# Staging of batch 1 moved into the first cross turn, the last batch's cross output in two parts, and the second norm's normalisation on VectorE

## What was changed

Batch 1's four first-half stagings leave the second fill turn and go into slots 2 to 11 of turn 0, which gets a plan of its own with batch 1's self attention later (slots 12 to 42 in place of 1 to 31). For batch 1 VectorE instead of GpSimd multiplies the cosines by the amplitudes, as for batch 0. For the last batch, reciprocals, difference and squares of heads 0 to 11 run in slots 52 to 57 of turn 7, their RMS factors in slot 61; the last four heads follow after the end of turn 7. Feature block 0 is transposed ahead of the last quad's output. In the last batch the block's output is merged in one operation per token block, with statistics between, and `x2T` is copied by ScalarE. In every batch the second norm's normalisation moves from GpSimd to VectorE, one slot later.

```diff
-            SPLIT1_EARLY=each(39, 2), T1_EARLY=each(41, 2))
-PLANS = {FIRST_TURN: ALONE, FIRST_TURN + 1: FILL}
+            SPLIT1_EARLY={}, T1_EARLY={})
+SECOND = Plan(SPLIT1_FIRST={2: 0, 4: 1, 7: 2, 9: 3}, T1_FIRST={4: 0, 7: 1, 9: 2, 11: 3}, SELF_START=(12, 17, 30, 35),
+              SPLIT1_LATE={18: 0, 20: 1, 22: 2, 24: 3}, T1_LATE=each(22, 2), ATT1_AT=44, WO1_AT=(45, 46), STATS1_AT=46,
+              NORM1_AT=47, X1_AT=48, X1T_AT=49, Q2_EARLY={50: 0, 53: 1}, V1=(43, 44))
+PLANS = {FIRST_TURN: ALONE, FIRST_TURN + 1: FILL, 0: SECOND}
 ...
-                    STATS3_AT=44, NORM3_AT=46)
+                    STATS3_AT=44, NORM3_AT=46, PART_AT=52)
+PLANS[B] = Plan(ATT2_FIRST=2)
+PART, REST = (0, 12), (12, H)
 ...
             def rotate(b, a):
 ...
-                if not b.exact and b.n == 0:
+                if not b.exact and b.n < 2:
 ...
                         if T.n < B - 1:
                             layer_norm_rstd(T, 2)
-                            normalise(T, 2, "x2")
 ...
-                        rms(T)
+                        (rest_rms if T.n == B - 1 else rms)(T)
+                    if X is not None and X.n == B - 1 and n == at.PART_AT + 9:
+                        part_rms(X)
+                    if T is not None and n == at.ATT2_FIRST:
+                        to_sbuf(T, "attT2", "attT2_sb", att_T, [0])
                     if T is not None and n == at.ATT2_AT:
-                        to_sbuf(T, "attT2", "attT2_sb", att_T)
+                        to_sbuf(T, "attT2", "attT2_sb", att_T, [1] if T.n == B - 1 else range(DC))
                     if T is not None and T.n == B - 1 and n == at.NORM2_AT:
                         last_rstd(T, 2)
+                    if T is not None and T.n == B - 1 and n == at.X2T_AT:
+                        to_sbuf(T, "x2T", "x2T_sb", att_T)
                     if T is not None and T.n == B - 1 and n == at.NORM3_AT:
 ...
+            def reciprocals_of(b, heads):
+                lo, hi = heads
+                wait(dve, b, "o2_sb", hi // 2 - 1)
+                v.reciprocal(rden2[:, :, lo:hi].rearrange("p a h j -> p a (h j)"), o2[:, :, 2 * lo:2 * hi, DH]
+                             ).then_inc(sem["rden2"], 1)
+                if heads is REST:
+                    wait_rest(dve, b, "rden2")
+                else:
+                    wait(dve, b, "rden2")
+                r = rden2[:, :, lo:hi]
+                v.tensor_tensor(r, r, lam_w[:, lo:hi].unsqueeze(1).broadcast_to((P, TB, hi - lo, 2)), ALU.mult
+                                ).then_inc(sem["rden2_lam"], 1)
+
+            ...
+            def difference_of(b, heads):
+                lo, hi = heads
+                if heads is REST:
+                    wait_rest(dve, b, "rden2_lam")
+                else:
+                    wait(dve, b, "rden2_lam")
+                num = o2[:, :, 2 * lo:2 * hi, 0:DH]
+                v.tensor_tensor(num, num, rden2[:, :, lo:hi].rearrange("p a h j -> p a (h j)").unsqueeze(3)
+                                .broadcast_to((P, TB, 2 * (hi - lo), DH)), ALU.mult).then_inc(sem["o2_norm"], 1)
+                if heads is REST:
+                    wait_rest(dve, b, "o2_norm")
+                else:
+                    wait(dve, b, "o2_norm")
+                both = o2[:].rearrange("p a (h j) c -> p a h j c", j=2)[:, :, lo:hi]
+                v.tensor_tensor(by_head(att2[:], lo, hi), both[:, :, :, 0, 0:DH], both[:, :, :, 1, 0:DH], ALU.add
+                                ).then_inc(sem["o2_diff"], 1)
 ...
+            def part_squares(b):
+
+                wait(dve, b, "o2_diff")
+                a4 = by_head(att2[:], *PART)
+                v.tensor_tensor(by_head(squares_sb, *PART), a4, a4, ALU.mult).then_inc(sem["o2_sq"], 1)
+                wait(dve, b, "o2_sq")
+                v.tensor_reduce(ms2[:, :, 0:PART[1]], by_head(squares_sb, *PART), AX.X, ALU.add).then_inc(sem["o2_ms"], 1)
+
+            def part_norm(b):
+                a4 = by_head(att2[:], *PART)
+                wait(dve, b, "rms_r")
+                v.tensor_tensor(a4, a4, ms2[:, :, 0:PART[1]].unsqueeze(3).broadcast_to((P, TB, PART[1], DH)), ALU.mult
+                                ).then_inc(sem["att2"], 1)
+
+            def rest_squares(b):
+                wait_rest(dve, b, "o2_diff")
+                a4 = by_head(att2[:], *REST)
+                v.tensor_tensor(by_head(squares_sb, *REST), a4, a4, ALU.mult).then_inc(sem["o2_sq"], 1)
+                wait_rest(dve, b, "o2_sq")
+                v.tensor_reduce(ms2[:, :, REST[0]:H], by_head(squares_sb, *REST), AX.X, ALU.add).then_inc(sem["o2_ms"], 1)
 ...
+            def last_kept(b):
+
+                wait(dve, b, "keep")
+                for a in range(TB):
+                    v.tensor_scalar(y[:, a, :], y[:, a, :], keep[:, a:a + 1], None, ALU.mult).then_inc(sem["h_gs"], 1)
+
+            def last_output(b):
+                g4 = g_t.rearrange("p c (e d) -> p (c e) d", d=D)
+                for a in range(TB):
+                    wait(dve, b, "h_g", a // 2)
+                    wait(dve, b, "h_gs", a)
+                    v.scalar_tensor_tensor(y[:, a, :], g4[:, a, :], sel[:, a:a + 1], y[:, a, :], ALU.mult, ALU.add
+                                           ).then_inc(sem["y3"], 1)
+                    if a:
+                        layer_norm_block(b, y, ("y3", a - 1), 3, a - 1)
+                layer_norm_block(b, y, ("y3", TB - 1), 3, TB - 1)
+                layer_norm_aggr(b, 3)
 ...
+                    if T is not None and T.n == B - 1 and n == 0:
+                        part_norm(T)
 ...
+                        if T.n == B - 1:
+                            for a in (2 * at.WO2_AT.index(n), 2 * at.WO2_AT.index(n) + 1):
+                                layer_norm_block(T, y, ("y2", a // 2), 2, a)
 ...
+                    if T is not None and T.n == B - 1 and n == at.LAST_BACK:
+                        reciprocals_of(T, REST)
+                        difference_of(T, REST)
+                        rest_squares(T)
+                        check_cross(T, REST)
+                    if T is not None and T.n < B - 1 and n == at.LAST_BACK:
                         cross_reciprocals(T)
 ...
+                    if X is not None and X.n == B - 1 and n == at.PART_AT:
+                        reciprocals_of(X, PART)
+                    if X is not None and X.n == B - 1 and n == at.PART_AT + 1:
+                        difference_of(X, PART)
+                    if X is not None and X.n == B - 1 and n == at.PART_AT + 3:
+                        part_squares(X)
+                    if X is not None and X.n == B - 1 and n == at.PART_AT + 5:
+                        check_cross(X, PART)
+                    if T is not None and n == (at.NORM2_AT if T.n == B - 1 else at.NORM2_AT + 1):
+                        normalise_here(T, 2, "x2")
 ...
+                    if T is not None and T.n == B - 1 and n == at.SELECT_AT:
+                        last_kept(T)
+                        last_output(T)
+                    if T is not None and T.n < B - 1 and n in at.OUT_AT:
 ...
+                    if T is not None and n == at.ATT2_FIRST:
+                        wait(pe, T, "att2")
+                        token_to_feature(T, "attT2", att2, [0])
                     if T is not None and n == at.ATT2_AT:
-                        wait(pe, T, "att2")
-                        token_to_feature(T, "attT2", att2)
+                        if T.n == B - 1:
+                            wait_rest(pe, T, "att2")
+                        else:
+                            wait(pe, T, "att2")
+                        token_to_feature(T, "attT2", att2, [1] if T.n == B - 1 else range(DC))
                     if T is not None and n == at.X2T_AT:
```

More of the change, by code:

```diff
@@ L66 @@
     K2_FIRST: dict = field(default_factory=dict)
+    SPLIT1_FIRST: dict = field(default_factory=dict)
+    T1_FIRST: dict = field(default_factory=dict)
     V2_FIRST: int = -1
@@ L79 @@
     LAST_BACK: int = 3
+    PART_AT: int = -9
+    ATT2_FIRST: int = -1
     MEAN_AT: int = 7
@@ L137, in slot_uses @@
                  ("A", ("kT1", 1, at.T1_LATE[n]), [("k1_stacked", TB + at.T1_LATE[n])])]
+    if n in at.T1_FIRST:
+        uses += [("A", ("qT1", 0, at.T1_FIRST[n]), [("q1_stacked", at.T1_FIRST[n])]),
+                 ("A", ("kT1", 0, at.T1_FIRST[n]), [("k1_stacked", at.T1_FIRST[n])])]
     if n in at.T1_EARLY:
@@ L146, in slot_uses @@
         uses += [("A", ("o1T", at.SELF_BACK[n]), [("att1", at.SELF_BACK[n])])]
+    if n == at.ATT2_FIRST:
+        uses += [("T", ("attT2", 0), [("attT2_sb", 0)])]
     if n == at.ATT2_AT:
-        uses += [("T", ("attT2", c), [("attT2_sb", c)]) for c in range(DC)]
+        uses += [("T", ("attT2", c), [("attT2_sb", c)]) for c in range(1 if at.ATT2_FIRST >= 0 else 0, DC)]
     if n == at.X2T_AT:
@@ L202, in slot_jobs @@
         jobs += [("A", ("q2", 0, at.Q2_EARLY[n]))]
+    if n in at.SPLIT1_FIRST:
+        jobs += [("A", (name, 0, at.SPLIT1_FIRST[n])) for name in ("qT1", "kT1")]
```

(97 more changed lines are left out.)

18 lines of the change are left out of this document (6 added, 12 removed).

## The computation

```python
# self attention: amplitude and phase, causal softmax, 16 heads of 16 features
q_amp = softplus(x @ Wq_amp.T); q_phi = pi * tanh(x @ Wq_phi.T)      # k alike
q_amp = q_amp / sqrt(mean(q_amp * q_amp) + eps)                      # per head
scores = (q_cos @ k_cos.T + q_sin @ k_sin.T) / 4 * exp(score_log_scale)
x = layernorm(x + (softmax(causal(scores)) @ v) @ Wo.T)
# cross attention: two softmaxes per head, their difference, RMS norm per head
attn = softmax(q1 @ k1.T / 4 + mask) - lam * softmax(q2 @ k2.T / 4 + mask)
out = attn @ v
out = out / sqrt(mean(out * out) + eps) * rms_scale * (1 - LAMBDA_INIT)
x = layernorm(x + out @ W_o)
# the best 384 of 512 tokens by x @ w_router go through the block
ff = x; ff[top_idx] = gelu(x[top_idx] @ w_block)
x = layernorm(x + ff)
```

## The kernel as it stood

| what | before |
|---|---|
| median of three, us | 1421.99 |
| the profiled execution's own time, us | 1423.33 |
| span of its profile, us | 1422.1 |
| TensorE busy | 1180.3 us, 83% |
| VectorE busy | 900.1 us, 63% |
| ScalarE busy | 901.4 us, 63% |
| GpSimd busy | 439.7 us, 31% |
| exponentials of the cross attention (line 846) | 512 of 1025 ns |
| first and last of them start at | 149.3 and 1371.4 us |
| normalisation on GpSimd (line 733) | 56 of 1332 ns |
| normalisation on VectorE, last batch (line 1257) | 8 of 407 ns |
| TensorE waiting for the normalised rows (tile y) | 10.1 us in 6 waits |
| one staging on VectorE, undisturbed (lines 1122 to 1133, 1049) | 2.6 us |
| sixteen fp16 transposes of one staging (line 1593) | 1.89 us |
| turn 7, 1281 to 1373 us, TensorE busy | 78.5 us |
| final stage T alone, 1373 to 1416 us, TensorE clock | 0.72 |

### Profiler output for the unedited kernel

The page is one execution under the profiler, slowest core; times in us unless marked ns, Lnnn a source line. Parts: engine busy times, 40 slices in busy tenths (PEclk is TensorE's granted clock), DMA queues, the critical chain, the costliest instruction groups (busy, mean ns, idle before and its releaser), DMA issues.

```text
span 1422.1 us, 21411 instructions
## 1 busy us (share of the span) xinstructions
PE 1180.3 (83%) x7586; PEld 496.3 (35%) x7586; DVE 900.1 (63%) x2359; ACT 901.4 (63%) x1023; POOL 439.7 (31%) x506
## 2 busy tenths in 40 slices
PE   6684889888998888889898889988888888989764
PEld 3342333334343343424333243433434243323212
DVE  4728455767567665657566675677666576646655
ACT  5452676685766856676666857568566766666651
POOL 5235113422253222612245122532226122300120
PEclk9797899999999999999999999999999999999886
DMA  6103465565747654485636657476554756688710
GB/s 179 40 1 89 101 177 151 142 181 130 178 127 163 167 152 142 119 202 132 165 110 148 195 127 184 132 159 170 142 148 126 180 139 163 186 207 240 263 46 17
DMA packets 104897, 206.87 MB, mean 145 GB/s; under 512 B 10385, under 2 KB 66321, under 8 KB 104785
## 3 DMA queue, kind: packets, MB, share of 16 engines
q1 hardware_dynamic: 103696, 201.51, 54.6%
q0 software_dynamic: 1088, 3.93, 0.7%
HBM read 184.43 MB, written 20.97 MB: 144 GB/s over the span
## 4 chain that ended last, share of the span: by engine, by line
PE 51%; DVE 22%; ACT 9%; issue 7%; DMA 6%; POOL 3%; SPq 1%; DVEq 0%; ACTq 0%
PE psM L1582 18%; PE psO L1740 10%; PE psM L1593 7%; PE psS L1719 5%; PE psM L1653 5%; ACT ex L846 3%; PE psO L1701 3%; DMA mask_t<-mask_dram 3%; PE psS L1686 3%; ACT ex L838 2%; DMA scratch<-stag 2%; DVE mask_t L1022 2%; POOL y L733 2%; DVE stag L1126 2%; DVE stag L1122 1%
## 5 line engine op out<-in xcount | busy, mean ns | idle before, releaser
L846 ACT ACTIVATE ex<-psS 128x1024 f32<-128x1024 f32 x512 | 507.7, 1025 | 283.8 <-PE psS L1719 282.4
L1740 PE MATMUL psO<-ex,vals 128*17 128x512 f32 x2048 | 279.6, 618 | 17.4 <-issue 8.3
L707 POOL TENSOR_SCALAR_AFFINE_SELECT ex<-ex 128x256 f32<-128x256 f32 (+1 forms) x224 | 111.5, 512 | 513.8 <-ACT ex L838 513.5
L1719 PE MATMUL psS<-q_st,k_st 64*128 64x512 f16 x1024 | 196.7, 396 | 39.0 <-ACT ex L846 37.0
L1022 DVE SCALAR_TENSOR_TENSOR mask_t<-mask_t 128x512 f32<-128x512 f32 x236 | 167.7, 713 | 58.3 <-DMA mask_t<-mask_dram 58.1
L838 ACT ACTIVATE ex<-psS 128x1024 f32<-128x1024 f32 x160 | 162.6, 1023 | 5.1 <-PE psS L1686 4.9
L1719 PEld LDWEIGHTS psS<-q_st,k_st 64*128 64x128 f16 x1024 | 46.3, 93 | 294.4 <-ACT ex L846 150.3
L1593 PE MATMUL psM<-ident,stag 128*128 128x128 f16 x1024 | 79.7, 230 | 64.3 <-DVE stag L1130 29.6
L1145 DVE CAST stag<-psM 128x512 f16<-128x512 f32 x64 | 44.2, 690 | 139.6 <-PE psM L1653 139.6
L1686 PE MATMUL psS<-q_st,k_st 128*128 128x384 f16 (+3 forms) x512 | 98.9, 308 | 24.6 <-ACT ex L838 16.6
L919 ACT ACTIVATE k_st<-psM 128x1024 f16<-128x1024 f16 x64 | 66.0, 1031 | 69.8 <-PE psM L1593 69.0
(11 more groups left out here) (145 smaller groups left out, 1782.7 us busy)
## 6 DMA issues: line engine op xcount, KB each, us to landing
mask_t<-mask_dram SPq DMA_DIRECT2D x236, 512.0 KB, 4.9
scratch<-stag SPq DMA_DIRECT2D x64, 256.0 KB, 3.1
k_st<-scratch SPq DMA_DIRECT2D x128, 128.0 KB, 6.2
q_st<-scratch SPq DMA_DIRECT2D x128, 128.0 KB, 4.0
q_st<-mask_dram SPq DMA_DIRECT2D x10, 512.0 KB, 7.3
k_st<-mask_dram SPq DMA_DIRECT2D x10, 512.0 KB, 6.7
xT<-xT_dram SPq DMA_DIRECT2D x8, 512.0 KB, 7.1
ctxT<-ctxT_dram SPq DMA_DIRECT2D x8, 512.0 KB, 4.7
```

The costliest lines, as they stand in the source:

```text
L707: nc.gpsimd.affine_select(out=view, in_=view, compare_op=ALU.is_ge, fill=0.0, base=0, pattern=[[0, view.shape[1]], [1, P]], channel_multip ...
L846: nc.scalar.activation(ex2(g), pair(b, 2, g)[:, :], ACT.Exp, scale=DH ** -0.5).then_inc(sem["exps2"], 1)
L1719: i = mm(pair(b, 2, n)[:, j * BANK:(j + 1) * BANK], k_st[rows, h, kb * P:(kb + 1) * P], q_st[rows, h, :], start=True, stop=True)
L1740: ins = mm(psO[cross_side(b, q)][32 * stream:32 * stream + VW, :], vals2[:, kb, 2 * q + hh, :], ex2(2 * i + hh)[:, j * BANK:(j + 1) * BANK ...
```

## Timing with the edit

New time over old: 0.9946, so faster.

The change makes the kernel a little faster: 1414.58 us (median of four runs, 1412.34 to 1416.21) against 1422.36 us before (1421.43 to 1423.16). The ratio is 0.9946, with a 95% interval of 0.9928 to 0.9964. That is 7.8 us, where 17.5 us were forecast, and the time lies outside the forecast's range of 1397 to 1413 us.

A forecast was written before the change was run, and what follows sets the result against it. VectorE was taken to bound the fill's end, TensorE the turns, and one dependent VectorE, TensorE and ScalarE chain the end. Staging move, end and second norm: 1422 - 4 - 10.5 - 3 = 1404.5 us, range 1397 to 1413.

The forecast's parts named there:

- The second norm: Normalisation moved to VectorE, 1.6 us against 5.3 on GpSimd; TensorE's 10.1 us of waits mostly go: minus 3 us.
- The fill: Before turn 0: without the four stagings the first exponential starts near 135 us, 14.5 us earlier; net of turn 0, minus 4.
- Turn 0: Takes the stagings at 8 us and batch 1's first norm at 3 us; VectorE and ScalarE have room.
- the stagings: In turn 0: sixteen transposes each, 7.6 us of TensorE in all, 8 us at the turn's present efficiency.
- batch 1's first norm: In turn 0: squeezed into slots 44 to 49 behind GpSimd's rotation, 3 us added.
- The end: The dependent chain after turn 7 on VectorE, TensorE and ScalarE, shortened by the last batch's new order: minus 10.5 us together.
- Reciprocals, difference and squares: After turn 7: VectorE's work from 1375.55 to 1385.48 us, with a quarter left, needs about 3.5 us: minus 6.5.
- Four of the eight transposes ahead of the last heads: After turn 7: one block's transposes go ahead, minus 1 us.
- Statistics between the halves of the projection: After turn 7: statistics run during the projection and save 0.7 us.
- The merge of the block's output with its statistics: Final chain: merged output and interleaved statistics cut 1407.72 to 1412.55 us to about 2 us, minus 2.8.
- Turn 7: Extra exponent work in slot 61 costs 0.5 us.
- The strongest way to end slower: Tight turn 0 stalls TensorE 12 us more, VectorE releases banks late, 2 us in seven turns: about 1428 us; slower 0.02.

## Looking back

### Why the prediction was wrong

**The main cause.** The measured 7.8 us come from the last batch's new order: with that part alone in the kernel the ratio was 0.9950 (0.9931 to 0.9968), 7.1 us, and with the whole change 0.9946 (0.9928 to 0.9964). The other two parts about cancel. The move of batch 1's staging out of the fill into turn 0, with the later order of turn 0 that it needs, was forecast to bring 4 us; alone it gave a ratio of 1.0015 (0.9997 to 1.0033), a loss of 2.1 us with an uncertainty of 2.6. The second norm on VectorE is probably a small gain, of about the 3 us forecast. The direction of the whole was right, the size less than half. Of the 9.7 us that are missing, some 6 are the staging move and some 3.5 the last batch.

**The fill: right.** The first exponential was forecast near 135 us, 14.5 us earlier; it came at 135.98 us, 13.3 us earlier, and at 137.5 us with the staging move alone. VectorE's splits were nearly the whole path there: it was busy 16.7 of the last 19.3 us before the first exponential, and stood three times 0.86 us behind TensorE's transposes.

**Turn 0: the step that failed.** The prediction put 8 us on the stagings and 3 us on batch 1's first norm, squeezed into slots 44 to 49, 11 in all; turn 0 grew by 15.5 us. With the stagings back in the fill and only turn 0's later order kept (batch 1's self attention in slots 12 to 42 in place of 1 to 31, and what follows it), turn 0 grew from 152.9 to 162.6 us. So the failed step is the price of the later order: 9.7 us where 3 were allowed, most of it at places other than the first norm. The stagings were priced too high rather than too low: they add 5.8 us in the changed kernel's profile and 2.0 in that of the staging move alone. Their transposes cost TensorE 5.0 us (1.59, 1.23, 1.07 and 1.07), and not the 7.6 us of the sum, which took four times the 1.89 us that sixteen of them need in the fill, at a granted clock of 0.5. (Scaled by the turn's 136 busy of 156 us, 7.6 also gives 8.7 and not 8.) Moving the four stagings and nothing more into an already late turn 0 even gained: 0.9982 without that step, 0.9946 with it, some 5 us with an uncertainty of 4.

Where the 9.7 us lie is seen when turn 0 is cut where slot 28 begins. First the kernel before, then the run with only the later order (length, then busy us of PE, PEld, DVE, ACT and POOL, the granted clock, the DMA share and GB/s):

```profile
149.30:222.38 73.08, 63.87 (x451) 23.34 (x452) 34.63 (x95) 51.41 (x57) 14.77 (x29) 0.95 0.63 166
222.38:302.22 79.84, 70.11 (x432) 29.04 (x430) 51.47 (x124) 55.23 (x64) 25.06 (x21) 0.98 0.59 150
```

```profile
148.14:214.35 66.21, 56.79 (x364) 19.66 (x365) 31.87 (x90) 42.00 (x47) 7.86 (x16) 0.89 0.79 186
214.35:310.71 96.36, 83.46 (x520) 33.87 (x518) 54.07 (x129) 64.83 (x73) 31.29 (x35) 0.95 0.48 124
```

Up to slot 28 the later order leaves TensorE idle as long as the old one (9.4 against 9.2 us), but at a clock of 0.89 instead of 0.95. Behind slot 28 it is idle 12.9 us instead of 9.7, at 0.95 instead of 0.98. The idle time is also more bunched: slots 24 to 27, into which stagings of the second half of batch 1's self attention now fall, hold 5.3 us of it, against 0.8 before. Over the turn the same 882 matmuls took 140.3 us at 0.93, against 134.0 us at 0.97, and TensorE was idle 3.4 us longer. The squeezed first norm, where the prediction put its 3 us, is not such a place: in slots 44 to 51 TensorE was idle 2.9 us, against 2.8 before, and its clock was 0.92 against 0.89. The run moved self attention, the late stagings, the first norm and the value projections together, so which of these moves costs most is not shown.

ScalarE's block of phases is no such place either, though it looks like one. Its 8.4 us leave TensorE without work for 4.4 us in the changed kernel and for 0.7 us before; but before, TensorE waits another 2.6 us right behind it for transposed rows, and in slots 40 to 43 it is idle 3.5 us before and 4.5 us with the later order.

The Trainium skill, "TensorE: Matmul & The Clock Gate", section "HAM oscillation — how this bites in real kernels", describes a kernel in which the wait between two groups of matmuls brings the clock down to half, so that the next group starts slowly. The trace agrees that stretches with waits get a lower clock. It differs in the size of the waits: the page's example has waits of some 3 to 5 us, and here single waits of 1.2 to 2.5 us went with the lower clock. These two stretches are from the run with the later order, around its waits in slots 24 to 26, and from the kernel before where no such wait is.

```profile
188.00:214.00 26.00, 20.66 (x140) 8.24 (x138) 14.29 (x43) 12.38 (x14) 2.15 (x3) 0.87 0.76 168
```

```profile
242.00:262.00 20.00, 20.00 (x96) 10.25 (x95) 11.99 (x31) 13.17 (x17) 8.60 (x9) 1.00 0.38 123
```

TensorE was busy 79% of the first and got a mean clock of 0.87; it was busy all of the second and got 1.00. Between 2.4 and 1.2 GHz a mean of 0.87 means that about a quarter of the stretch ran at the lower level (0.26 at half speed).

In the changed kernel a mask load adds to this. VectorE, in order, stood for 3.9 us in front of a mask block before it could copy a staged tile out of TensorE's bank, and TensorE stood 2.85 us behind it. Rows of VectorE and TensorE in the timeline of the kernel after:

```profile
158.17 0.69 DVE L1064 SCALAR_TENSOR_TENSOR mask_t<-mask_t 128x512 f32<-128x512 f32 x1 [3.88 <-DMA mask_t<-mask_dram]
...
158.79 0.69 DVE L1097 COPY q_st<-psM 128x1024 f16<-128x1024 f16 x1
...
159.62 0.66 PE L1745 MATMUL psM<-ident,oT 128*128 128x128 f32 x2 [2.85 <-DVE q_st L1097]
```

It is not there every time: with the staging move alone turn 0 took 164.6 us, and 3.3 of the 3.8 us less were won before slot 12. Nor does it settle the length of turn 0: with the second norm back on GpSimd the same 3.3 us were won there, and turn 0 still took 168.1 us.

**The end: right in kind, too large in size.** Forecast was 10.5 us less, with the 0.5 us for slot 61 already in it; measured are 8.4 us less behind the last exponential and 1.9 us more in turn 7, so 6.5 in the profile, and 7.1 us by the ratio of the run with this part alone.
- Reciprocals, difference and squares for four heads in place of sixteen on VectorE: 6.5 forecast, 6.3 measured (9.9 to 3.6 us). Right.
- Four of the eight transposes ahead of the last heads: 1 forecast, 0.9 measured (with the copy to the end, 2.6 to 1.8 us). Right.
- Statistics between the halves of the projection: 0.7 forecast, 0.5 measured. Right.
- The merge of the block's output with its statistics: 2.8 forecast, 1.1 measured from the projection's start on. This is the largest miss of the part. The merge and its statistics, 4.8 us before, were to take about 2 us; they took 4.3, of which 1.1 are the products with keep, which stand in front of the merge, and 3.2 the merge and the statistics. The products wait for the ranking on VectorE, which before ended out of sight behind TensorE's projection. Once the path through TensorE and ScalarE was shorter, VectorE itself was the last.
- Not forecast: the projection after the RMS norm took 6.17 us instead of 5.38, because TensorE's clock was lower there (0.60 in that stretch, 0.69 before), 0.8 us given back. The block's projection later got more (0.80 against 0.68) and took 4.6 us instead of 5.4, but by then the ranking on VectorE was the last.
- Not forecast: between the second norm's statistics and the block's projection 5.25 us instead of 5.79, 0.5 us won; ScalarE now copies the transposed rows, which before stood behind routing work on VectorE.
- Turn 7: 0.5 forecast for the extra exponents on ScalarE, 1.9 measured. The larger part looks like VectorE's: its copy of the cross output of heads 12 and 13 stood behind squares and checks of the first twelve heads, and ScalarE waited for the scores held up behind it. No run moves this work away, so the split is a reading of the trace. Rows of the changed kernel:

```profile
1368.39 0.69 DVE L1205 COPY oT<-psO 128x512 f32<-128x512 f32 x1
...
1369.14 0.66 PE L1745 MATMUL psM<-ident,oT 128*128 128x128 f32 x4 [1.82 <-DVE oT L1205]
...
1370.16 1.94 ACT L868 ACTIVATE ex<-psS 128x1024 f32<-128x1024 f32 x2 [2.44 <-PE psS L1871]
```

The last 16 slots of turn 7 take 18.4 us instead of 16.1. The same 18.4 stand in the profile of the run with the last batch's order alone, and the same 16.1 in the run with the staging move alone.

**The second norm: probably right, not settled, and from a misread price.** The forecast was 3 us, from 10.1 us of waits of TensorE for the normalised rows. Only 5.8 us of these, in five waits, are waits for GpSimd. The sixth, 4.3 us, is the last batch's, whose norm was on VectorE already, so that in truth this part of the change concerns batches 0 to 6 alone. With the norm back on GpSimd the ratio was 0.9970 against 0.9946, and in the kernel without the staging move it was 0.9950 against 0.9925: both times 3.5 us, each with an uncertainty of about 4. TensorE's waits for these rows, 2.3 to 5.8 us in six turns in the profiles with the norm on GpSimd, are gone in those with it on VectorE. Turns 1 to 6 took 971.5 to 975.1 us in the four profiles with it (mean 973.3) and 973.2 to 978.9 us in the four without it (mean 976.0). All this leans to a gain of about 3 us, but the two groups overlap.

**The strongest way to end slower** was a tight turn 0 plus a VectorE that releases banks late in every turn. Its price of 12 us more in turn 0 and 2 us in each of seven turns gives 1430.5 us from the forecast of 1404.5, and not the 1428 us stated. The first half of it came true in part (15.5 us in place of 11), the second did not: turns 1 to 6 took 973.3 us against 975.5 before.

### What to carry to other kernels

Work taken out of a pipeline's fill is gained only if the turn that takes it does not lose as much. Price the moved work and the new order apart: here the four stagings cost 2 to 6 us in turn 0, and the later order that made room for them cost 9.7 us. Look for where the displaced jobs now bunch, and do not take every long wait for a loss: the wait behind ScalarE's phases nearly had an equal in the kernel before (4.5 against 3.5 us of idle time in these slots).

A looser order can cost TensorE twice, once as idle time and once as matmuls at a lower clock. Which is larger varied: with the later order alone 3.4 us of idle time and 6.3 us of slower matmuls, in the changed kernel 7.7 and 2.8 us.

In a final dependent chain each term can be read from the rows, but check which second path ends just behind the one that is cut, and what the work moved ahead of the chain stands in front of. Before a wait is counted as a gain, check in which turns it lies and whether the change touches them.

### What the runs showed of the hardware

The same 882 matmuls of turn 0 cost more where the granted clock was lower: 134.0 us of busy time at 0.97 in the kernel before, 134.8 at 0.96 with the stagings in the fill and the old order, and 140.3 at 0.93 with the later order, where no single wait was longer than 4.4 us. In the shorter final chain TensorE's clock was 0.60 and not 0.69 in the projection after the RMS norm (6.17 us for sixteen matmuls of 128 x 256 instead of 5.38), and 0.80 and not 0.68 in the block's projection (4.6 us instead of 5.4).

A price read in a stretch at half clock is too high for one at full clock: sixteen fp16 transposes took 1.89 us in the fill, at a granted clock of 0.5, and 1.07 us in turn 0 of the changed kernel from 149.7 us on, at 1.00; the first sixteen there, at 140.9 us, still took 1.59 us.
